# Four attention layers: float32r scores in the second layer, 32-row strips for scores and max tiles in the last two

### What is the reference?

```python
# layer 2 (code: layer == 1), after the squeeze-and-excite gain
att = softmax(einsum('bhnd,bhdm->bhnm', q, k) * scale, axis=-1)      # 4 heads, d = 32
o = einsum('bhdn,bhnm->bhdm', v, att)
return o * sigmoid(gate(o)) + o
# layer 3 (layer == 2)
S = einsum('bhqd,bhkd->bhqk', Qh, Kh) / sqrt(16); A = softmax(S)     # 8 heads, d = 16
out = x + (A @ Vh) @ Wo + bo
# layer 4 (layer == 3): group norm, then the same with 8 heads, d = 16
weight = softmax(einsum('bct,bcs->bts', q * scale, k * scale)); a = einsum('bts,bcs->bct', weight, v)
return x + w_proj a + b_proj
```

### What does the change do?

In layer 1 q and k are each split into two parts that are written as float32r (high, and the rest); the four products of parts times 32 channels fill 128 rows, and each half of a score tile is one matmul in place of two. In layers 2 and 3 each matmul of a max tile or of a half score tile is replaced by four matmuls of 32 stationary columns each, one to each 32-partition strip of the PSUM tile, with the same moving data. In layer 1 the two halves of the mix run one after the other at one point. The buffers of the float32r rows and of the bf16 rows share memory; so the two rows of ones are copied again for each turn of layer 2.

```diff
-L1_ROWS = len(TERMS) // 2 * DIM[1]
+WIDE_TERMS = [("h", "h"), ("h", "l"), ("l", "h"), ("l", "l")]
+L1_ROWS = len(WIDE_TERMS) * DIM[1]
...
+            def strips(tile, left, right):
+                for strip in range(4):
+                    rows = slice(32 * strip, 32 * strip + 32)
+                    ins = pe.matmul(tile[rows, :], left[:, rows], right, start=True, stop=True, tile_position=(0, 32 * strip))
+                return ins
...
                     h, c = 4 * (u // 2) + i // 8, 4 * (u % 2) + i // 2 % 4
-                    pe.matmul(tile[:, :], q_rows[s][0:SPLIT, h, chunk(c)], k_rows[s][0:SPLIT, h, keys],
-                              start=True, stop=True).then_inc(S["max_tile"], 1)
+                    strips(tile, q_rows[s][0:SPLIT, h, chunk(c)], k_rows[s][0:SPLIT, h, keys]).then_inc(S["max_tile"], 1)
...
                     for j in halves:
-                        keys = HALVES[j]
-                        for a in (h, 4 + h):
-                            ins = pe.matmul(tile[:, keys], q_rows[s][0:L1_ROWS, a, chunk(c)], k_rows[s][0:L1_ROWS, a, keys],
-                                            start=a == h, stop=a != h)
+                        ins = pe.matmul(tile[:, HALVES[j]], q_wide[s][0:L1_ROWS, h, chunk(c)], k_wide[s][0:L1_ROWS, h, HALVES[j]],
+                                        start=True, stop=True)
...
-                        ins = pe.matmul(tile[:, HALVES[j]], k_rows[s][0:SHIFT, h, chunk(c)], q_rows[s][0:SHIFT, h, HALVES[u % 2]],
-                                        start=True, stop=True)
+                        ins = strips(tile[:, HALVES[j]], k_rows[s][0:SHIFT, h, chunk(c)], q_rows[s][0:SHIFT, h, HALVES[u % 2]])
...
-                        if i >= 6 and i % 4 == 2:
-                            mix1(i // 4 - 1, j)
+                        if i >= 6 and i % 4 == 2 and j == 1:
+                            for part in range(2):
+                                mix1(i // 4 - 1, part)
...
+            def wide_rows(s):
+                yield from idle(2)
+                sp.wait_ge(S["q_wide_high"], t["q_wide_high"].next())
+                stack_wide(q_wide[s], q_high[:, :].bitcast(F32), 0, "h")
+                yield from idle(3)
+                sp.wait_ge(S["k_wide_high"], t["k_wide_high"].next())
+                stack_wide(k_wide[s], k_high[:, :].bitcast(F32), 1, "h")
...
+            def split_wide(s):
+                yield from idle(2)
+                for name, whole, high in (("q", q[s], q_high), ("k", k[s], k_high)):
+                    pool.wait_ge(S[f"{name}_wide_high"], t[f"{name}_wide_high"].next())
+                    for i, half in enumerate(HALVES):
+                        ins = pool.tensor_tensor(whole[:, half], whole[:, half], high[:, half].bitcast(F32), ALU.subtract)
```

More of the change, by code:

```diff
@@ L29 @@
 F32 = mybir.dt.float32
+F32R = mybir.dt.float32r
 BF16 = mybir.dt.bfloat16
@@ L140 @@
 V_STEPS = 2 * 2
+WIDE_STEPS = 10
 SPLIT_STEPS = 14
@@ L146 @@
     NORM_STEPS + SILU_STEPS + QK_STEPS + V_STEPS,
-    MIX_STEPS + EXCITE_STEPS + QK_STEPS + SPLIT_STEPS + LAND_STEPS[1],
+    MIX_STEPS + EXCITE_STEPS + QK_STEPS + WIDE_STEPS + LAND_STEPS[1],
     GATE_STEPS + QK_STEPS + SPLIT_STEPS + LAND_STEPS[2] + AHEAD,
@@ L254, in build @@
         k = pair("k", [C, N])
-        q_rows = pair("q_rows", [128, 8, N], BF16)
-        k_rows = pair("k_rows", [128, 8, N], BF16)
+        q_wide = pair("q_wide", [128, HEADS[1], N], F32R)
+        k_wide = pair("k_wide", [128, HEADS[1], N], F32R)
+        q_rows, k_rows = ([rows[:, :, :].bitcast(BF16).rearrange("p h (a n) -> p (h a) n", a=2) for rows in wide]
+                          for wide in (q_wide, k_wide))
         v_full = pair("v_full", [128, CH, C])
@@ L268, in build @@
         xn = sb("xn", [C, N])
-        qp = {part: sb(f"q_{part}", [C, N], BF16) for part in "hml"}
-        kp = {part: sb(f"k_{part}", [C, N], BF16) for part in "hml"}
+        q_high, k_high = sb("q_high", [C, N], F32R), sb("k_high", [C, N], F32R)
+        qp, kp = ({"h": high[:, 0:HALF].bitcast(BF16), "m": high[:, HALF:N].bitcast(BF16)} for high in (q_high, k_high))
+        qp["l"], kp["l"] = (sb(f"{n}_low", [C, N], BF16) for n in "qk")
+        ones = sb("ones", [2, 1, N], BF16)
         inv_rows = [qp["h"][0:12, :], kp["h"][0:12, :]]
@@ L338, in build @@
             xn_ready=1, scaled=1, q_high=1, q_rest=1, q_middle=1, q_low=1, k_high=1, k_rest=1, k_middle=1, k_low=1,
+            q_wide_high=1, q_wide_low=1, k_wide_high=1, k_wide_low=1,
             rows_landed=16, den_landed=16, inv_ready=1, inv_landed=16, pooled_ready=1, gain_ready=1, vec_did=1,
             x0=16, x1=16, stored=16, columns_in=16, first_in=16, rest_in=16, derived_ready=1, power_ready=1, pads_ready=1,
-            ones_ready=1, fold_full=1, fold_taken=1, ones_landed=16, groups_in=16,
+            ones_ready=1, fold_full=1, fold_taken=1, groups_in=16,
             spread_full=1, spread_taken=1, unit_scaled=1,
@@ L550, in enter @@
                     yield from project(turn, 1, xn)
-                    t["rows_landed"].n += 2 * len(TERMS)
-                    yield from idle(SPLIT_STEPS - V_STEPS + LAND_STEPS[1])
+                    t["rows_landed"].n += 2 * len(WIDE_TERMS)
+                    yield from idle(WIDE_STEPS - V_STEPS + LAND_STEPS[1])
                 if layer == 2:
@@ L561, in enter @@
                     yield from project(turn, 2, xs[s])
-                    t["rows_landed"].n += 2 * len(TERMS)
+                    t["rows_landed"].n += 2 * len(TERMS) + 1
                     yield from idle(SPLIT_STEPS - V_STEPS + LAND_STEPS[2])
@@ L717, in start @@
                     pe.wait_ge(S["rows_landed"], t["rows_landed"].so_far())
-                if turn == 2 * SLOTS:
-                    pe.wait_ge(S["ones_landed"], 2 * 16)
                 scores(s, layer, 0, slot_layer(turn - 1)[1], first=first)
@@ L809, in _, with stack_wide, stack @@
             sp.wait_ge(S["ones_ready"], 1)
[L810 to L816, removed]
+            def stack_wide(rows, source, side, part):
+                for i, term in enumerate(WIDE_TERMS):
+                    if term[side] == part:
+                        sp.dma_start(rows[i:L1_ROWS:len(WIDE_TERMS), :, :].bitcast(F32), source).then_inc(S["rows_landed"], 16)
+            def wide_rows(s):
[5 more added lines that the diff above has]
+                stack_wide(k_wide[s], k_high[:, :].bitcast(F32), 1, "h")
+                yield
+                sp.wait_ge(S["q_wide_low"], t["q_wide_low"].next())
+                stack_wide(q_wide[s], q[s][:, :], 0, "l")
+                yield from idle(2)
+                sp.wait_ge(S["k_wide_low"], t["k_wide_low"].next())
+                stack_wide(k_wide[s], k[s][:, :], 1, "l")
+                yield from idle(WIDE_STEPS - 8)
+            def stack(s, rows, name, part):
                 for i, term in enumerate(TERMS):
                     if term[name == "k"] == part:
-                        r, step, h = (i % 3, 3, heads * (i // 3)) if layer == 1 else (i, len(TERMS), 0)
                         source = (qp if name == "q" else kp)[part]
-                        sp.dma_start(rows[s][r:d * step:step, h:h + heads, :], source[:, :]).then_inc(S["rows_landed"], 16)
+                        sp.dma_start(rows[s][i:SPLIT:len(TERMS), :, :], source[:, :]).then_inc(S["rows_landed"], 16)
             def rows(s, layer):
@@ L826, in rows @@
                 sp.wait_ge(S["q_high"], t["q_high"].next())
-                stack(s, layer, q_rows, "q", "h")
+                stack(s, q_rows, "q", "h")
+                if layer == 2:
+                    sp.dma_start(k_rows[s][SPLIT:SHIFT, :, :], ones[:, :, :].broadcast_to([2, 8, N])).then_inc(S["rows_landed"], 16)
                 yield from idle(4)
                 sp.wait_ge(S["k_high"], t["k_high"].next())
-                stack(s, layer, k_rows, "k", "h")
+                stack(s, k_rows, "k", "h")
                 yield
                 sp.wait_ge(S["q_middle"], t["q_middle"].next())
-                stack(s, layer, q_rows, "q", "m")
+                stack(s, q_rows, "q", "m")
                 yield from idle(3)
                 sp.wait_ge(S["q_low"], t["q_low"].next())
-                stack(s, layer, q_rows, "q", "l")
+                stack(s, q_rows, "q", "l")
                 yield
                 sp.wait_ge(S["k_middle"], t["k_middle"].next())
-                stack(s, layer, k_rows, "k", "m")
+                stack(s, k_rows, "k", "m")
                 yield
                 sp.wait_ge(S["k_low"], t["k_low"].next())
-                stack(s, layer, k_rows, "k", "l")
+                stack(s, k_rows, "k", "l")
                 yield from idle(SPLIT_STEPS - 13)
@@ L901, in enter @@
                     yield from idle(MIX_STEPS + EXCITE_STEPS + QK_STEPS)
-                    yield from rows(s, 1)
+                    yield from wide_rows(s)
                     yield from idle(LAND_STEPS[1])
@@ L972, in split @@
                 yield from idle(SPLIT_STEPS - 14)
```

(33 more changed lines are left out.)

### Where does the old version spend its time?

How to read it: one execution, slowest core, us unless ns; L and a number is a source line. 1 busy time by engine, 2 the same in 40 slices (tenths; PEclk the granted TensorE clock), 3 DMA queues, 4 the chain that set the end, 5 groups by cost and what they waited for, 6 DMA issues and landing times.

```text
span 695.4 us, 8643 instructions; the slowest of 8 cores (686.7 to 695.4 us)
## 1 busy us (share of the span) xinstructions
PE 639.6 (92%) x3225; PEld 222.6 (32%) x3225; DVE 506.1 (73%) x917; ACT 428.6 (62%) x550; POOL 85.4 (12%) x90
## 2 busy tenths in 40 slices
PE   5889889998898778999999999999999999999996
PEld 4445454232322221332332323232233233232222
DVE  3553465577576984889989787989886998988561
ACT  3463545687683333676676667776757776677582
POOL 3000050041060000022000203200201300002000
PEclk9999999999997977999999999999999999999998
DMA  5000070043070000024000002500000700000000
GB/s 156 0 1 0 1 182 0 1 115 67 0 182 1 0 0 1 1 78 105 1 1 3 4 1 57 127 2 3 3 1 14 170 0 1 6 2 0 1 31 30
DMA packets 13675, 23.56 MB, mean 34 GB/s; under 512 B 3108, under 2 KB 3364, under 8 KB 13506
## 3 DMA queue, kind: packets, MB, share of 16 engines
q1 hardware_dynamic: 13346, 22.94, 13.4%
q10 hardware_dynamic: 288, 0.08, 0.1%
HBM read 2.65 MB, written 1.05 MB: 5 GB/s over the span
## 4 chain that ended last, share of the span: by engine, by line
PE 73%; DVE 13%; issue 6%; ACT 5%; POOL 2%; DMA 1%; DVEq 0%; ACTq 0%; POOLq 0%
PE mix_ps L669 16%; PE side_ps L504 16%; PE score_ps L612 14%; DVE row_max L1373 6%; PE mix_ps L640 4%; PE score_ps L604 4%; PE side_ps L419 4%; DVE probs L1506 3%; PE mix_ps L658 2%; PE score_ps L598 2%; PE side_ps L428 2%; PE side_ps L658 2%; PE side_ps L480 2%; ACT probs L1204 1%; ACT probs L1198 1%
## 5 line engine op out<-in xcount | busy, mean ns | idle before, releaser
L1373 DVE TENSOR_REDUCE row_max<-side_ps 128x1 f32<-128x512 f32 x512 | 323.1, 683 | 62.7 <-PE side_ps L504 61.7
L1204 ACT ACTIVATE probs<-score_ps 128x1024 f32<-128x1024 f32 x256 | 250.0, 1021 | 104.1 <-PE score_ps L612 104.0
L504 PE MATMUL side_ps<-k_rows,q_rows 96*128 96x512 bf16 x512 | 197.4, 389 | 15.1 <-DVE row_max L1373 12.6
L612 PE MATMUL score_ps<-q_rows,k_rows 98*128 98x512 bf16 x512 | 171.8, 380 | 1.9 <-ACT probs L1204 1.3
L1198 ACT ACTIVATE probs<-probs,row_shift 128x1024 f32<-128x1024 f32 x80 | 91.5, 1145 | 83.7 <-DVE probs L1506 83.7
L669 PE MATMUL mix_ps<-probs,v_pad 128*32 128x512 f32 x1024 | 136.4, 605 | 0.6 <-ACT probs L1204 0.6
L1506 DVE TENSOR_SCALAR_CACHE_REDUCE probs<-score_ps 128x1024 f32<-128x1024 f32 x80 | 96.9, 1219 | 39.8 <-PE score_ps L604 27.0
L504 PEld LDWEIGHTS side_ps<-k_rows,q_rows 96*128 96x128 bf16 x512 | 49.4, 97 | 174.3 <-DVE row_max L1373 112.7
L604 PE MATMUL score_ps<-k_rows,q_rows 96*128 96x512 bf16 x256 | 70.8, 399 | 5.2 <-DVE probs L1506 4.7
L612 PEld LDWEIGHTS score_ps<-q_rows,k_rows 98*128 98x128 bf16 x512 | 49.2, 98 | 63.2 <-ACT probs L1204 14.6
L979 POOL TENSOR_TENSOR y<-y,xn 128x512 f32<-128x512 f32 x12 | 15.2, 1268 | 218.3 <-ACT xn L1105 218.3
(11 more groups left out here) (139 smaller groups left out, 447.1 us busy)
## 6 DMA issues: line engine op xcount, KB each, us to landing
q_rows<-q_h SPq DMA_DIRECT2D x18, 256.0 KB, 3.9
k_rows<-k_h SPq DMA_DIRECT2D x18, 256.0 KB, 4.5
q_rows<-q_m SPq DMA_DIRECT2D x12, 256.0 KB, 5.2
k_rows<-k_m SPq DMA_DIRECT2D x12, 256.0 KB, 4.6
q_rows<-q_l SPq DMA_DIRECT2D x6, 256.0 KB, 4.0
k_rows<-k_l SPq DMA_DIRECT2D x6, 256.0 KB, 4.7
weights_sb<-weights SPq DMA_DIRECT2D x1, 1168.0 KB, 11.5
x_in<-x SPq DMA_DIRECT2D x2, 512.0 KB, 7.2
```

The costliest lines, as they stand in the source:

```text
L504: pe.matmul(tile[:, :], q_rows[s][0:SPLIT, h, chunk(c)], k_rows[s][0:SPLIT, h, keys], start=True, stop=True).then_inc(S["max_tile"], 1)
L612: ins = pe.matmul(tile[:, HALVES[j]], k_rows[s][0:SHIFT, h, chunk(c)], q_rows[s][0:SHIFT, h, HALVES[u % 2]], start=True, stop=True)
L1204: act.activation(probs[:, n % RING, :], score_ps[n % 2][:, :], ACT.Exp, scale=SCALE[layer]).then_inc(S["probs_ready"], 1)
L1373: vec.tensor_reduce(row_max[s][:, i:i + 1], tile[:, :], AX.X, ALU.max).then_inc(S["max_taken"], 1)
```

### How fast was the old version?

| | |
|---|---|
| median of 3 runs | 697.23 us |
| profiled execution, span | 695.4 us |
| PE busy | 639.6 us (92%), 3225 matmul records |
| DVE busy / ACT busy | 506.1 us (73%) / 428.6 us (62%) |
| max tiles (L504), 96x512 bf16 | 512 matmuls |
| scores of layers 2 and 3 (L612), 98x512 bf16 | 512 matmuls |
| scores of layer 1 (L604), 96x512 bf16 | 256 matmuls |
| mix of layers 2 and 3 (L669), 128x512 f32, 32 columns | 1024 records, two for each matmul |
| maximum of a max tile on DVE (L1373) | 512, mean 683 ns |
| negated scores and row maximum on DVE in layer 1 (L1506) | mean 1219 ns |
| exponential on ACT, layer 1 (L1198) / layers 2 and 3 (L1204) | mean 1145 ns / 1021 ns |

### What did the forecast say?

TensorE was taken to bound the kernel where the change acts, with VectorE close behind. 697 us less 19 us net in the last two layers and 11 us in the second layer gave 667 us, range 645 to 700 us.

### Faster or slower?

Change in run time: -4.0%.

The changed kernel takes 669.39 us (median of 4 runs, 667.86 to 670.6) against 697.55 us before. The ratio is 0.9603, 95% interval 0.9577 to 0.963: 28 us less.

A forecast was written before the change was run, and what follows sets the result against it.

The forecast's parts named there:

- Strips remove the change of form around the mix: Last two layers: with everything in strips a group takes 2.6 us instead of 2.84 us; 128 groups save 31 us.
- Four strips go in the time of one full-array matmul: Last two layers: four matmuls of 32 columns take 0.22 us, like the one full-array bf16 matmul they replace.
- The strongest argument against the change: Last two layers: strip loads and matmuls don't overlap, a tile takes 0.30 us, the kernel about 738 us; slower had 0.20.
- Single full-array matmuls pay instead: Among strips: about 60 projections, transposes and out matmuls pay the change of form, some 12 us, leaving net about 19 us.
- The float32r matmul goes at the bf16 rate: Second layer: if float32r runs at the bf16 rate, 1.7 us of TensorE are left where 16 bf16 matmuls took 3.5 us.
- VectorE becomes the bound of the second layer: Second layer: VectorE, at 1.3 us a tile, bounds a group of four score tiles at about 5.3 us, from 6.6 us.
- The forecast of 11 us for this layer: Second layer: 1.3 us for each of 16 groups, counted as 11 us since VectorE also has next-layer maxima in the second turn.

### Why was the prediction right, and which of its terms missed?

**The total.** 667 us was predicted, between 645 and 700; 669.39 us was measured. The main cause of the outcome is two separate gains of some 14 us each: in the last two layers TensorE no longer changes its form around the mix (from matmuls over the full array to column strips of 32 and back), and in the second layer a half score tile is one float32r matmul in place of two bf16 ones and the two value halves of the mix run together. With the column strips put back into full-array matmuls the changed kernel took 682.9 us; with the strips as the only change the kernel before took 683.2 us; with both changes 669.4 us, with none 697.7 us. That the total came so near is in part luck: in the second layer the forecast was 3.8 us too low, and in the last two layers some 5 us of waits were left out, while the single full-array matmuls were priced too high.

**Strips remove the change of form around the mix: right.** A group of two score tiles, four max tiles and one mix was to go from 2.84 to 2.6 us, since an fp32 matmul takes 0.86 us where the strip mix took 0.99 us, and the tile behind it 0.32 instead of 0.22 us. The trace after shows 2.60 us, with the mix at 0.86 and the tile at 0.22 us; with full-array tiles put back the group took 2.84 us again. What was only inferred from the mix was then shown directly: with score tiles in strips and max tiles in the full array the form changed eight times a group, each change between bf16 tiles cost about 0.1 us, a group took 3.49 us and the kernel 752.7 us. What happens inside TensorE at such a change was not isolated.

**Four strips go in the time of one full-array matmul: right.** The strongest argument against the change was that four loads and four matmuls would not fit into 0.22 us; at 0.30 us the kernel was put at 738 us, a sum that left out the 12 us for single matmuls of the next paragraph. Four strips took 0.22 us. The Trainium skill, "TensorE: Matmul & The Clock Gate", Part 3 (Packing small matmuls), says that matmuls in distinct column groups run concurrently; the 0.22 us here agrees. It gives 2.38 times the speed for three tiles at N = 512. These rows would be four times for four tiles, if a strip alone takes as long as a full-array tile, which no run here measured.

**Single full-array matmuls pay instead: right, but priced too high.** The prediction took about 60 of them for 12 us. Call the stretch from the last copy of the second layer's mixed values (259.3 us in the changed kernel) to the end the late stretch. Its records give 45 stands, places where full-array matmuls now stand among strips: 12 of projections, 6 of value projections, 6 of output projections, 12 of spread inverses, 4 of group norm, 2 of the gate and 3 of the denominators' sums. A projection costs 0.10 us going in and 0.19 us going out, and 33 stands at 0.29 us make 9.6 us; that figure was measured at projections and taken over for the others. The 12 spread inverses, whose stationary operand has 12 rows, pay nothing new: one takes 0.31 us to the next start among strips, and 0.32 us among full-array tiles. The small matmuls that turn the maxima, eight columns wide, go in 0.22 us behind the strips, as strips do.

Together 128 x 0.24 = 31 us, less 9.6 us, leaves 21 us, where the prediction had 19 us. The traces bear this out. These are the first and the 127th of the 128 mixes of the last two layers, first of the changed kernel, then of the variant that differs from it only by full-array tiles in these layers:

```profile
265.33 1.03 PE L682 MATMUL mix_ps<-probs,v_pad 128*32 128x512 f32 x8
652.85 1.03 PE L682 MATMUL mix_ps<-probs,v_pad 128*32 128x512 f32 x8
```

```profile
267.47 1.07 PE L679 MATMUL mix_ps<-probs,v_pad 128*32 128x512 f32 x8
669.82 1.06 PE L679 MATMUL mix_ps<-probs,v_pad 128*32 128x512 f32 x8
```

From the one to the other it is 387.5 us in place of 402.4 us (402.4 us in the kernel before, too), 14.8 us less. In between TensorE stood idle for 11.6 us in the changed kernel and for 6.9 us in the variant, so the strips won about 20 us and 5 us of it went into waits that the prediction left out. In the late stretch, against the variant, TensorE's waits for VectorE's maxima rose from 2.6 to 4.5 us and those for ScalarE's exponentials from 1.3 to 2.8 us. VectorE needs 2.48 us a group and is now only 0.12 us faster than TensorE.

The whole late stretch fell by 14.5 us against the kernel before, but only by 13.0 us against the variant. The difference is the end of the kernel, behind the last of these mixes: it took 13.2 us with the clock at 0.82 in the changed kernel, 13.1 us at 0.81 in the kernel before, and 11.7 us at full clock in the variant (the changed kernel, then the variant; PE clock is the third last figure):

```profile
652.85:666.00 13.15, 7.68 (x64) 3.16 (x56) 1.90 (x4) 2.33 (x3) 0.00 (x0) 0.82 0.10 40
```

```profile
669.82:681.50 11.68, 6.29 (x61) 2.62 (x60) 1.91 (x4) 2.21 (x3) 0.00 (x0) 1.00 0.12 45
```

**The float32r matmul goes at the bf16 rate: nearly, but the first of each run is slower.** This step of the prediction put each at 0.22 us. In the run of four that starts at 159.35 us in the changed kernel, the second, third and fourth start as follows (the second line holds the third and the fourth):

```profile
159.68 0.40 PE L618 MATMUL score_ps<-k_wide,q_wide 128*128 128x512 f32 x1
159.92 0.63 PE L618 MATMUL score_ps<-k_wide,q_wide 128*128 128x512 f32 x2
160.15 0.40 PE L618 MATMUL score_ps<-k_wide,q_wide 128*128 128x512 f32 x1
```

Inside the run the distance is 0.23 to 0.24 us, but from the first to the second it is 0.34 us. It is 0.33 or 0.34 us as well in all 13 runs that begin behind a wait at full clock, where a first bf16 half tile took 0.23 us in the kernel before. The two halves before the mix take 0.66 us (162.55 to 163.21): 0.34 us for the first, and 0.33 us for the second with the change into strips. A group has three such runs, so its eight halves take some 0.4 us more of TensorE than forecast. The weight load is what differs in the records, 189 ns in the median against 98 ns for bf16, and these 91 ns are near the 0.1 us that the first of a run takes longer; that its load is what is not hidden there is likely, but was not isolated. The Trainium skill, "TensorE: Matmul & The Clock Gate", Part 2 (LDWEIGHTS), has the load time go with the columns alone, P / 1.2, some 107 ns for 128 columns. The bf16 loads of 128 columns agree; the float32r loads don't, nor do the bf16 loads of 32 columns, whose records last 95 ns in the mean where the rule gives some 27 ns, and the measurement decides.

**VectorE becomes the bound of the second layer: partly.** A group of the second layer is four score tiles with their mix. The prediction gave it 5.3 us, 1.3 us of VectorE for each tile; it went from 6.60 to 5.72 us. The four row maxima with their successors closely behind are 4.73 us (5.72 less the one wait), since their records overlap and they start 1.12 to 1.24 us apart. The 0.99 us left is VectorE waiting for scores behind the mix. So VectorE's work had been put 0.6 us too high and its wait for TensorE left out: 0.9 us gained a group where 1.3 us was forecast. The joined value halves, which the prediction did not price, are part of it: with them apart, as before the change, a group took 6.19 us and the kernel 674.3 us, so of the second layer's part of 14.8 us (697.7 to 682.9, with full-array tiles in the last two layers) 4.9 us are the joined halves, and the rest is what the float32r scores with their shorter split bring; these two were not measured apart. The forecast of 11 us for this layer was 3.8 us too low, although each group gave less than forecast: 1.3 us for each of eight groups made 10 us in the layer's first turn, and almost nothing was left for the second, which VectorE shares with the maxima of the next layer. Measured, the first turn gained 8.2 us (its scores begin at 107.6 instead of 108.7 us and its mixed values are copied at 168.9 instead of 178.2 us), and the second still gained 5.5 us.

**The clock took a little back.** In the second turn of layer 1 (the second image) TensorE waits for VectorE's maxima some 20 times (17 waits of 6.7 us in total after, 22 of 10.0 us before), and its mean granted clock was 0.86 before and 0.81 after. Stretches of the changed kernel and of the kernel before:

```profile
169.00:259.00 90.00, 72.07 (x422) 24.74 (x425) 71.22 (x125) 46.00 (x78) 12.60 (x16) 0.81 0.16 36
```

```profile
178.00:274.00 96.00, 80.40 (x339) 22.99 (x335) 71.65 (x125) 46.40 (x78) 13.03 (x16) 0.86 0.14 34
```

Here is one case in which the clock fell to the lower of its two levels, 1.2 GHz, behind a piece in which TensorE waited, in the layer's first turn of the changed kernel. From 146.0 to 149.2 us TensorE was busy for 1.29 us of 3.2 us, and then the granted clock was 0.51. By stretch and by TensorE's timeline:

```profile
151.00:152.60 1.60, 1.60 (x9) 0.40 (x12) 1.26 (x4) 1.50 (x5) 0.00 (x0) 0.51 0.95 325
```

```profile
151.03 1.80 PE L671 MATMUL mix_ps<-probs,v_scaled 128*32 128x512 f32 x8
152.65 1.03 PE L671 MATMUL side_ps<-probs,v_scaled 128*32 128x512 f32 x8
```

The half mix takes 1.62 us from start to start there, and 0.88 us at full clock. That the second turn gained 5.5 us and the first 8.2 us is in keeping with the lower clock, but its share was not isolated.

### What carries over to other kernels?

Where a stream of matmuls mixes full-array tiles with column strips, look at the distance of starts at each seam: here nearly every pair of seams cost 0.2 to 0.3 us, and bringing the bulk of the stream into the form of the minority removed them at no cost in rate, 0.22 us for four strips as for one full tile. Count the stands that stay behind in the other form before taking the gain, and look at how near the next engine is: of 31 us of seams removed, some 10 us came back in single projections and 5 us in waits for others. And read the matmul rate of a new type from the distances of its own starts, the first of a run apart from the rest: float32r ran at 0.23 us inside a run and at 0.34 us for its first.

### What did the runs show that was not expected?

- Column strips of 96 or 98 rows with the same bf16 moving data run four at a time with nothing lost: 0.22 us for four matmuls and four loads, in an unbroken stream.
- A change of form costs about the same both ways between bf16 tiles, 0.10 and 0.11 us (0.32 and 0.33 us in place of 0.22); leaving an fp32 matmul for another form costs more, 0.13 us from the mix into a full-array tile (0.99 us from start to start against 0.86) and 0.19 us from a projection into strips (1.05 against 0.86).
- A matmul of eight stationary columns without a strip position behaves as a strip does: in the changed kernel it stood 0.22 us behind the strips before it, as any strip tile would, where a full-array tile stands 0.32 us behind:

```profile
534.91 0.39 PE L499 MATMUL side_ps<-k_wide,q_wide 96*32 96x512 bf16 x4
535.13 0.28 PE L529 MATMUL side_ps<-ident_b,neg_parts 128*8 128x128 bf16 x2
```

- A matmul of 12 stationary rows over 128 columns already paid for its neighbours of 96 rows in the full-array stream: it took 0.32 us to the next start there, and 0.31 us among strips.
- A float32r matmul of 128 x 512 over 128 columns costs 0.23 us inside a run and 0.34 us as the first of one, and its record of the load lasts 189 ns, where bf16 has 0.22 us, 0.23 us and 98 ns.
